# Rotating K and Q on VectorE straight from PSUM, with the order of loads, copies, sums and group scales changed in four stages

### Which function is being tuned?

```python
def _rope(x):
    ...
    freqs = jnp.repeat(freqs, 2, axis=-1)
    cos, sin = (jnp.cos(freqs), jnp.sin(freqs))
    x2 = x.reshape(*x.shape[:-1], DQ // 2, 2)
    rot = jnp.stack([-x2[..., 1], x2[..., 0]], axis=-1).reshape(x.shape)
    return x * cos + rot * sin
...
q = (hidden_states @ Wq).reshape(N, t, H, DQ).transpose(0, 2, 1, 3)     # H 16, DQ 128
k = (hidden_states @ Wk).reshape(N, t, G, DQ).transpose(0, 2, 1, 3)     # G 4
v = (hidden_states @ Wv).reshape(N, t, G, DV).transpose(0, 2, 1, 3)
q = _rope(q)
k = _rope(k)
...
scores = jnp.einsum('bhtd,bhsd->bhts', q, k) + _alibi(t)[None]
scores = 30.0 * jnp.tanh(scores / math.sqrt(DQ) / 30.0)
probs = jax.nn.softmax(jnp.where(causal, scores, -jnp.inf), axis=-1)
ctx @ Wo + bo
...
scale = jnp.clip(jnp.mean(jnp.abs(w_g), axis=-1, keepdims=True), 1e-08, None)
q = jnp.clip(jnp.round(w_g / scale), -1, 1)
...
x = x + attention(_layernorm(x))
x = x + ffn(_layernorm(x))
```

### What was edited?

The columns of each head of Wk and Wq are reordered, so that the even dims come out on partitions 0 to 63 and the odd ones on 64 to 127, and the sine table has its sign folded in. The copy on ScalarE and the permutation on TensorE are gone for K and for Q: VectorE multiplies the PSUM bank by cosine, and forms the sine product in two half products, each read from the other partition half. The load of Wv waits for one more x tile and has a semaphore for each quarter. The copies of the transposed tiles stand ahead of the statistics of later tiles while t < 0. In attention the spread of a group's inverse stands behind the values' product of one block earlier (`m - 3` for `m - 4`), and the 64 magnitude sums go with blocks 12, 14, ..., 138 where they went with 0, 2, ..., 126. In the Wo stage each item's magnitudes, parts, sum and ternary step come one to two steps sooner, and the ternary step of item 6 moves there from the start of the feed-forward part.

```diff
-    ang = pos[None, :] * np.repeat(inv, 2)[:, None]
+    ang = pos[None, :] * np.tile(inv, 2)[:, None]
     cos_fm = np.cos(ang).astype(np.float32)
     sin_fm = np.sin(ang).astype(np.float32)
+    sin_fm[64:] = -sin_fm[64:]
 
...
+    halves = np.concatenate([np.arange(0, 128, 2), np.arange(1, 128, 2)])
+    wk = np.ascontiguousarray(np.asarray(ins["Wk"], dtype=np.float32).reshape(16, 128, 4, 128)[..., halves].transpose(1, 2, 0, 3))
     wv = np.ascontiguousarray(np.asarray(ins["Wv"], dtype=np.float32).reshape(16, 128, 512).transpose(1, 0, 2))
-    wq = np.ascontiguousarray(np.asarray(ins["Wq"], dtype=np.float32).reshape(16, 128, 16, 128).transpose(2, 1, 0, 3))
+    wq = np.ascontiguousarray(np.asarray(ins["Wq"], dtype=np.float32).reshape(16, 128, 16, 128)[..., halves].transpose(2, 1, 0, 3))
     bo_fm = np.ascontiguousarray(np.asarray(ins["bo"], dtype=np.float32).reshape(128, 16))
...
-        g.wait_ge(s["xt_ld1"], 32)
+        g.wait_ge(s["xt_ld0"], 48)
         for i in range(4):
             g.dma_start(out=sb["wvb"][:, i * 2048:(i + 1) * 2048],
-                        in_=ap["wv"][:, i * 2048:(i + 1) * 2048]).then_inc(s["wv_ld"], 16)
+                        in_=ap["wv"][:, i * 2048:(i + 1) * 2048]).then_inc(s[f"wv_ld{i}"], 16)
 
...
@@ -392,6 +383,8 @@
     def kv_act(self, a):
         s, sb, NT = self.s, self.sb, self.NT
         for t in range(-6, NT + 1 + self.VLAG):
+            if t < 0:
+                self.act_copies(a, t + 4)
             if 0 <= t + 5 < NT:
                 u = t + 5
                 b = 4 * (u % 2)
@@ -406,19 +399,8 @@
                 a.wait_ge(s["v_mm"], n + 1)
                 a.activation(out=sb["vtm"][:, n * 512:(n + 1) * 512], in_=self.v_bank[n % 2],
                              func=AF.Copy).then_inc(s["v_ev"], 1)
-            if 0 <= t < NT:
-                a.wait_ge(s["k_mm"], t + 1)
-                if t >= 2:
-                    a.wait_ge(s["kro_rot"], t - 1)
-                    a.wait_ge(s["kro_t1"], t - 1)
-                a.activation(out=sb[f"kraw{t % 2}"][:], in_=self.k_bank[t % 2],
-                             func=AF.Copy).then_inc(s["kro_raw"], 1)
-            if 0 <= t + 4 < NT:
-                u = t + 4
-                src = self.tp[0][:].rearrange("p (k n) -> p k n", n=128)
-                a.wait_ge(s["tp0"], u + 1)
-                a.copy(out=self.q_in_tile(u)[:, 0:8, :], in_=src[:, :, 0:32]).then_inc(s["qi_ev"], 1)
-                a.copy(out=self.lnfm_tile(u)[:, 0:8, :], in_=src).then_inc(s["tpe0"], 1)
+            if t >= 0:
+                self.act_copies(a, t + 4)
             if 0 <= t + 6 < NT:
                 u = t + 6
                 b = 4 * (u % 2)
@@ -428,6 +410,16 @@
                 a.wait_ge(s["ln_ln"], u + 1)
                 a.activation(out=sb["lsc"][:, b + 2:b + 3], in_=sb["lsc"][:, b + 1:b + 2], func=AF.Exp,
                              scale=-0.5).then_inc(s["ln_rs"], 1)
+
+    def act_copies(self, a, u):
+
+        s, sb = self.s, self.sb
+        if not 0 <= u < self.NT:
+            return
+        src = self.tp[0][:].rearrange("p (k n) -> p k n", n=128)
+        a.wait_ge(s["tp0"], u + 1)
+        a.copy(out=self.q_in_tile(u)[:, 0:8, :], in_=src[:, :, 0:32]).then_inc(s["qi_ev"], 1)
+        a.copy(out=self.lnfm_tile(u)[:, 0:8, :], in_=src).then_inc(s["tpe0"], 1)
...
                 pe.wait_ge(s["tpe1"], 4 * ch + 4)
                 if t >= 2:
-                    pe.wait_ge(s["kro_raw"], t - 1)
+                    pe.wait_ge(s["kro_t1"], t - 1)
+                    pe.wait_ge(s["kro_t2"], t - 1)
                 for dc in range(16):
                     mm = pe.matmul(self.k_bank[t % 2], sb["wkb"][:, g * 2048 + dc * 128:g * 2048 + dc * 128 + 128],
                                    lnfm[:, dc * 512:(dc + 1) * 512], start=(dc == 0), stop=(dc == 15))
@@ -466,22 +459,14 @@
                     tr.then_inc(s[f"tp{j}"], 1)
             if t >= self.VLAG:
                 n = t - self.VLAG
-                if n == 0:
-                    pe.wait_ge(s["wv_ld"], 64)
                 if n >= 2:
                     pe.wait_ge(s["v_ev"], n - 1)
                 for dc in range(16):
+                    if n == 0 and dc % 4 == 0:
+                        pe.wait_ge(s[f"wv_ld{dc // 4}"], 16)
                     mm = pe.matmul(self.v_bank[n % 2], self.lnfm_tile(n)[:, dc, :], sb["wvb"][:, dc * 512:(dc + 1) * 512],
                                    start=(dc == 0), stop=(dc == 15))
                 mm.then_inc(s["v_mm"], 1)
-            if 0 <= t < NT:
-                if t == 0:
-                    pe.wait_ge(s["c_ld"], 80)
-                pe.wait_ge(s["kro_raw"], t + 1)
-                if t >= 2:
-                    pe.wait_ge(s["kro_t2"], t - 1)
-                pe.matmul(self.r_bank[t % 2], sb["rot_pt_sb"][:], sb[f"kraw{t % 2}"][:],
-                          start=True, stop=True).then_inc(s["kro_rot"], 1)
 
     def kv_dve(self, v):
         s, sb, NT = self.s, self.sb, self.NT
@@ -491,9 +476,12 @@
                 ch, g = n // 4, n % 4
                 at = g * 4096 + ch * 512
                 v.wait_ge(s[f"cs_ld{ch % 2}"], 32 * (ch // 2 + 1))
-                self.dve_rope(v, "kro_", n, sb[f"kraw{n % 2}"][:], self.r_bank[n % 2],
+                v.wait_ge(s["k_mm"], n + 1)
+                self.dve_rope(v, "kro_", n, self.k_bank[n % 2],
                               sb[f"csb{ch % 2}"][:], sb[f"ssb{ch % 2}"][:], sb["rt1"][:], sb["rt2"][:],
                               sb["kfm"][:, at:at + 512])
+            if t < 0:
+                self.dve_copies(v, t + 4)
             if 0 <= t + 6 < NT:
                 u = t + 6
                 b = 4 * (u % 2)
@@ -508,12 +496,8 @@
                 v.wait_ge(s["ln_mv"], u + 1)
                 v.tensor_scalar(sb["lsc"][:, b + 1:b + 2], sb["lsc"][:, b + 1:b + 2], LN_EPS, None,
                                 ALU.add).then_inc(s["ln_ve"], 1)
-            if 0 <= t + 4 < NT:
-                u = t + 4
-                src = self.tp[1][:].rearrange("p (k n) -> p k n", n=128)
-                v.wait_ge(s["tp1"], u + 1)
-                v.tensor_copy(out=self.q_in_tile(u)[:, 8:16, :], in_=src[:, :, 0:32]).then_inc(s["qi_ev"], 1)
-                v.tensor_copy(out=self.lnfm_tile(u)[:, 8:16, :], in_=src).then_inc(s["tpe1"], 1)
+            if t >= 0:
+                self.dve_copies(v, t + 4)
             if 0 <= t + 6 < NT:
                 u = t + 6
                 b = 4 * (u % 2)
@@ -521,15 +505,25 @@
                 v.scalar_tensor_tensor(sb["lsc"][:, b + 3:b + 4], sb["lsc"][:, b:b + 1], -1.0,
                                        sb["lsc"][:, b + 2:b + 3], ALU.mult, ALU.mult).then_inc(s["ln_nb"], 1)
 
-    def dve_rope(self, v, R, n, raw, rot, cos, sin, t1, t2, out):
+    def dve_copies(self, v, u):
+
+        s, sb = self.s, self.sb
+        if not 0 <= u < self.NT:
+            return
+        src = self.tp[1][:].rearrange("p (k n) -> p k n", n=128)
+        v.wait_ge(s["tp1"], u + 1)
+        v.tensor_copy(out=self.q_in_tile(u)[:, 8:16, :], in_=src[:, :, 0:32]).then_inc(s["qi_ev"], 1)
+        v.tensor_copy(out=self.lnfm_tile(u)[:, 8:16, :], in_=src).then_inc(s["tpe1"], 1)
+
+    def dve_rope(self, v, R, n, raw, cos, sin, t1, t2, out):
+
 
         s = self.s
-        v.wait_ge(s[R + "raw"], n + 1)
         if n:
             v.wait_ge(s[R + "out"], n)
         v.tensor_mul(t1, raw, cos).then_inc(s[R + "t1"], 1)
-        v.wait_ge(s[R + "rot"], n + 1)
-        v.tensor_mul(t2, rot, sin).then_inc(s[R + "t2"], 1)
+        v.tensor_mul(t2[0:64], raw[64:128], sin[64:128])
+        v.tensor_mul(t2[64:128], raw[0:64], sin[0:64]).then_inc(s[R + "t2"], 1)
         v.wait_ge(s[R + "t1"], n + 1)
         v.wait_ge(s[R + "t2"], n + 1)
         view = (lambda x: x) if out.ndim == 2 else (lambda x: x.rearrange("p (k n) -> p k n", n=128))
@@ -559,43 +553,24 @@
             g.dma_start(out=sb[f"wqh{h % 3}"][:],
                         in_=ap["wq"][h * 128:(h + 1) * 128, :]).then_inc(s[f"wq_ld{h % 3}"], 16)
 
-    def q_act(self, a):
-        s, sb = self.s, self.sb
+    def q_pe(self, pe):
+        s, sb = self.s, self.sb
+        pe.wait_ge(s["c_ld"], 64)
+        pe.wait_ge(s["kro_t1"], self.NT)
+        pe.wait_ge(s["kro_t2"], self.NT)
+        pe.wait_ge(s["qi_ev"], 2 * self.NT)
         for n in range(32):
-            a.wait_ge(s["q_mm"], n + 1)
+            h, tc = n // 2, n % 2
+            pe.wait_ge(s[f"wq_ld{h % 3}"], 16 * (h // 3 + 1))
             if n >= 2:
-                a.wait_ge(s["qro_rot"], n - 1)
-                a.wait_ge(s["qro_t1"], n - 1)
-            if n == 0:
-                self.after_kv(a)
-            a.activation(out=sb[f"qraw{n % 2}"][:], in_=self.k_bank[n % 2],
-                         func=AF.Copy).then_inc(s["qro_raw"], 1)
-
-    def q_pe(self, pe):
-        s, sb = self.s, self.sb
-        pe.wait_ge(s["kro_raw"], self.NT)
-        pe.wait_ge(s["qi_ev"], 2 * self.NT)
-        for n in range(33):
-            h, tc = n // 2, n % 2
-            if n < 32:
```

(126 more changed lines are left out.)

### Where does the old version spend its time?

One profiled execution on the slowest core, in us unless ns is written; L12 is line 12 of the kernel. 1 busy time (PEld: TensorE's weight loads), 2 busy tenths in 40 slices (PEclk: granted clock), 3 DMA queues, 4 the chain that ended last, 5 costly groups with the idle time before them and its releaser, 6 DMA issues.

```text
span 2594.9 us, 40217 instructions; the slowest of 8 cores (2584.4 to 2594.9 us)
## 1 busy us (share of the span) xinstructions
PE 2370.0 (91%) x13956; PEld 1072.7 (41%) x13956; DVE 1679.7 (65%) x2248; ACT 1571.8 (61%) x1264; POOL 350.3 (14%) x428
## 2 busy tenths in 40 slices
PE   1999998778777778998999999999999999999999
PEld 1555443333322223433444444444444444444444
DVE  3777254577777652358777777777777776665664
ACT  3655212479999996443666666666666666564552
POOL 0000000000000000001322222222222221000000
PEclk9999998799999999999999999999999999999999
DMA  8444143333444333863244444444444447655640
GB/s 197 164 148 144 35 96 60 64 66 66 82 74 75 64 65 78 194 151 54 45 71 69 71 69 71 68 70 70 67 73 68 69 73 136 129 106 108 128 98 33
DMA packets 63269, 231.54 MB, mean 89 GB/s; under 512 B 7776, under 2 KB 8160, under 8 KB 58976
## 3 DMA queue, kind: packets, MB, share of 16 engines
q0 software_dynamic: 42624, 155.21, 36.6%
q1 hardware_dynamic: 20448, 73.76, 8.1%
HBM read 367.35 MB, written 16.78 MB: 148 GB/s over the span
## 4 chain that ended last, share of the span: by engine, by line
PE 72%; ACT 10%; issue 9%; DVE 5%; DMA 3%; POOL 0%; DVEq 0%; ACTq 0%; POOLq 0%; SPq 0%
PE pq L1239 24%; PE pq L1300 17%; ACT p4b L768 7%; PE pf4t L1239 6%; PE pq L587 4%; PE pq L451 4%; PE pq L936 4%; PE pf5t L474 2%; PE pf4t L474 2%; PE pf7t L1130 2%; ACT u L757 2%; DMA xt<-x_all 1%; PE pq L649 1%; DVE part L825 1%; PE psS L1149 1%
## 5 line engine op out<-in xcount | busy, mean ns | idle before, releaser
L1239 PE MATMUL pq<-ln2x,slots 128*128 128x512 bf16 x1968 | 523.0, 381 | 11.6 <-DVE ln2x L1041 11.5
L1239 PE MATMUL pq<-ln2x,slotsb 128*128 128x512 bf16 x1280 | 338.6, 379 | 0.1
L1300 PE MATMUL pq<-hn,slots 128*128 128x512 bf16 x1472 | 319.7, 379 | 0.0
L1115 ACT ACTIVATE ab<-slots 128x2048 bf16<-128x2048 bf16 x122 | 232.4, 1905 | 134.2 <-DVE slots L1199 80.5
L757 ACT ACTIVATE u<-pq 128x2048 f32<-128x2048 f32 (+1 forms) x144 | 250.0, 1736 | 74.2 <-PE pq L654 48.5
L1196 DVE TENSOR_TENSOR ab<-ab,sc 128x2048 bf16<-128x2048 bf16 x192 | 277.4, 1445 | 20.0
L1239 PEld LDWEIGHTS pq<-ln2x,slots 128*128 128x128 bf16 x1968 | 189.1, 98 | 230.0 <-issue 26.5
L1359 ACT ACTIVATE sqb<-hn 128x512 bf16<-128x512 bf16 x128 | 80.7, 631 | 317.1 <-DVE hn L1379 223.4
L1194 DVE TENSOR_TENSOR ab<-ab,th 128x2048 bf16<-128x2048 bf16 x192 | 239.3, 1246 | 25.6 <-DVE th L1172 25.3
L768 ACT ACTIVATE p4b<-u 128x2048 bf16<-128x2048 f32 (+1 forms) x144 | 253.3, 1760 | 0.0
L1117 ACT ACTIVATE slots<-slots 128x2048 bf16<-128x2048 bf16 x122 | 233.2, 1912 | 11.7 <-ACT ab L1115 0.7
(11 more groups left out here) (140 smaller groups left out, 3103.9 us busy)
## 6 DMA issues: line engine op xcount, KB each, us to landing
slots<-w POOLq DMA_DIRECT2D x122, 512.0 KB, 5.2
slotsb<-w POOLq DMA_DIRECT2D x70, 512.0 KB, 5.2
xt<-x_all SPq DMA_DIRECT2D x32, 1024.0 KB, 5.1
aw<-w POOLq DMA_DIRECT2D x64, 512.0 KB, 6.2
wqh<-wq POOLq DMA_DIRECT2D x16, 512.0 KB, 5.1
xt_own<-xt_own SPq DMA_DIRECT2D x16, 512.0 KB, 8.6
x1s<-x SPq DMA_DIRECT2D x16, 512.0 KB, 7.8
x1l<-x1s SPq DMA_DIRECT2D x16, 512.0 KB, 7.0
```

The lines of the kernel that those rows point to most:

```text
L1115: a.activation(out=ab, in_=w, func=AF.Abs).then_inc(s["q_abs"], 1)
L1239: mm = pe.matmul(self.f1_out(m, tc), self.slot(m)[:, dc * 128:(dc + 1) * 128], self.half("ln2x", dc, tc), start=(dc == 0), stop=(dc == 15))
L1300: mm = pe.matmul(self.f2_bank[2 * (d % 2) + tc], w[:, k * 128:(k + 1) * 128], hn[:, hc * OWN + tc * 512:hc * OWN + tc * 512 + 512], start= ...
```

### How long did it take before?

| | us |
|---|---|
| median of 3 runs (2594.41 to 2641.78) | 2597.12 |
| the profiled execution, its time / its span on the slowest core | 2596.79 / 2594.9 |
| TensorE busy (share of the span) | 2370.0 (91%) |
| VectorE busy | 1679.7 (65%) |
| ScalarE busy | 1571.8 (61%) |
| the eight cores' spans | 2584.4 to 2594.9 |

### What happened to the run time?

| | before | after |
|---|---|---|
| median, us (6 runs each) | 2597.16 | 2556.16 |
| the profiled execution, its time / its span, us | 2596.79 / 2594.9 | 2554.80 / 2553.3 |
| TensorE / VectorE / ScalarE busy, us | 2370.0 / 1679.7 / 1571.8 | 2347.1 / 1727.4 / 1536.1 |

What follows compares the result with a forecast made beforehand. TensorE was taken to bound the K/V, Q, output projection and feed-forward stages, ScalarE most of attention. Terms 23 + 12 + 16 + 3 = 54 gave 2597 - 54 = 2543 us, range 2522 to 2565.

Steps and rivals of the forecast that it cites:

- the rotation: K/V and Q stages: 64 rotations leave TensorE, at 0.36 us each worth 23 us.
- the third one, in attention: First twelve blocks of attention: earlier spread and six sums leaving gain 16 us of ScalarE's 27 idle ones.
- VectorE's extra pass: K/V and Q tiles: three products for two, 0.68 us each; VectorE's 6.7 us per K/V tile stays below TensorE's 7 to 8.5.
- the way to a slower kernel that it named: K/V stage: cross-half reads or PSUM cosine products take three times as long, about 2610 us; chance of slower 0.03.
- That two banks suffice: K/V and Q stages: with VectorE's work per tile below TensorE's 7 to 8.5 us, two banks should suffice.
- Start-up: Before the first K matmul: copies first and Wv one tile later start it near 45 us, not 61.66; 12 us kept.
- The give-back: Start-up: some of the earlier first K matmul is lost as the next tiles and Wv arrive; 12 us kept.
- The earlier spread: Attention's short groups: spread one score product sooner, part of the 16 us together with six sums leaving.
- nothing comes in the long groups: Attention's long groups: ScalarE is the limit, so no gain there.
- Wo and feed-forward: Wo stage, TensorE idle about 15 us of 240: earlier ternary steps, one fewer before the second normalization, may give 3 us.

### Why was the prediction right in direction and range, and 13 us too hopeful?

The forecast was 54 us less, 2543 us in a range from 2522 to 2565; 41 us less were measured, 2556 us. The likelier of its two main outcomes, faster by over 2% with a chance of 0.53, did not come: it was 1.5%. Its sum had the rotation as the largest term, and the largest that was measured is the third one, in attention.

- **The main cause of the gain is the move of VectorE's magnitude sums out of the short groups of attention.** With the sums alone put back at blocks 0 to 126 the kernel took 2573.9 us for 2556.2. A short group is one chain over VectorE, TensorE and ScalarE: the group's softmax sums are copied and inverted, the inverse is spread, the result scaled, and the next group waits behind it. In the group that was read in that kernel a 3.6 us magnitude sum stood between the spread and the scaling, and 3.1 us of it were waited for. The forecast gave attention's first blocks 16 us for the sums and an earlier spread together, from 27 us of ScalarE's idle time in a 50 us window; blocks 0 to 12 gained 17.8 us and attention as a whole 21. That term was right in size, and in mechanism as to the sums; the spread is told below.
- **The step that failed is the size of the rotation, the first term: 23 us forecast, 8 measured.** With the rotation alone changed the kernel took 2588.6 us for 2596.6. The forecast put 0.36 us on each rotation, a little under a row of the start-up stretch in which the rotation took 0.38 us and the next K tile began 0.45 us after it. That was a matmul with a gap behind it. In the steady stream the next began 0.22 us after the rotation, K tiles were 8.02 us apart before and 7.80 after, and 64 times 0.22 are 14 us and not 23. A duration of 0.38 us in a row is latency, in part overlapped by the neighbours, and is not what goes away with the instruction. The Trainium skill, TensorE: Matmul & The Clock Gate, section Single matmul latency, gives (398 + N) / 2.4 ns for one matmul, which makes an estimate of 379 ns for 512 columns, as the rows have it; its section Back-to-back issue gap gives 216 ns for the gap by itself and about 131 ns for a sustained stream of weight loads and matmuls. The trace shows the 216 ns and not the 131: 32 Q tiles of 16 such pairs took 112.0 us with 1.2 us of waiting, 0.216 us each.
- **VectorE's extra pass was not free, though the forecast put it at nothing.** A half product of 64 partitions takes the 0.69 us of a full one, as the forecast had assumed, and the steady stream ran at TensorE's 7.80 us per K tile; so the way to a slower kernel that it named, products three times as long, did not come. The Trainium skill, VectorE: DVE Perf Modes, section on the TRN2 errata, gives a fp32 tensor_tensor add as (N + 151) / 0.96 ns, 691 ns for 512 elements per partition, with no term for partitions; the trace agrees for products of both shapes, here with one operand in PSUM. Off the path in the steady stage, the pass counts in two places. VectorE paced the first K tiles (the statistics of x tiles start 6.86 us apart there, for 6.03 before), which put the first V matmul 1.7 us later (84.4 for 82.75, medians of the cores) when the rotation alone was changed; 0.8 us of that were there at the first K matmul already, ahead of any rotation. And the third Q tile now waits 1.2 to 4.3 us for a PSUM bank that VectorE can't release before its cosine and sine tables are loaded. On the core with the longest wait the granted clock was 0.58 in the 8 us around the wait's end and the Q stage took 117.5 us, as long as before the change (117.1): all that the rotation gave in that stage was gone there. With one product in place of two halves, which leaves out their exchange, the first V matmul came 1.6 us sooner, the wait fell to 0.3 to 2.6 us, and the median core took some 4 us less (2545.5 to 2547.2 us for 2550.2 to 2552.5); the slowest core's time was too scattered to confirm that. That two banks suffice was right in the steady stream and wrong at the Q stage's first tiles.
- **Start-up: 12 us forecast, 6.2 measured** (with the old start-up put back 2562.4 us). The first K matmul did come near the forecast 45 us, at 46.46, 15 us sooner. The give-back had been foreseen and undersized. What sets the pace there is the arrival of x tiles beside Wv's four loads: with Wv held two tiles longer the wait moved from x tile 6 to x tile 8. The median core then took some 3 us less (2547.4 to 2549.0 us), but the slowest core's time stayed, 2556.7 us.
- **The earlier spread brought nothing in sum.** Put back, the kernel took 2555.8 us. By the medians of the cores it is worth 5.0 us in blocks 0 to 12 and costs 3.1 in blocks 12 to 24 and 4.3 in blocks 50 to 120, where ScalarE has no gap but the one that the late score product makes. The forecast said that nothing comes in the long groups; a cost there it did not see. The spread's effect hangs on the sums: with the sums still at the early blocks, attention took 550.3 us with the earlier spread and 558.9 without (and without the new start-up), with the sums moved 534.2 and 532.3. So the move of the sums is worth 16.1 us beside the earlier spread and 26.6 beside the old one.
- **Wo and feed-forward: 3 us forecast.** From the first feed-forward matmul to the end, 1441.3 us became 1437.8 (medians of the cores). The kernel with the rotation alone, which has the old order of ternary steps, took 1441.4 there, and the five other variants, which have the new one, 1437.6 to 1438.0. In the Wo stage itself no gain shows: 141.9 us before, 139.7 after, and 137.9 with the rotation alone and the old order. TensorE's wait for the second normalization at its first weights went from 11.5 to 8.4 us. That the ternary step of item 6 is the reason was not tried by itself.

The terms as measured one at a time are 17.7 + 8 + 6.2 + 0 + 3.4 = 35 of 41 us. About 6 us are not assigned. Putting the sums or the spread back alone undercounts the two together: attention took 558.9 us with both at their old places and 534.2 with both moved, 24.7 us, where one at a time gives 16.1 and -1.9. That is more than the 6 us, so it may be all of them; no run put just these two back together, and the scatter between cores at the Q and Wo stages was not measured apart.

### What carries over to other kernels?

Price an instruction that leaves a busy engine by the distance between the starts of its neighbours in the steady stream, with it and without it, not by its duration or by a row from the start-up. When work moves to another engine, ask what that engine's data waits for: a buffer that it now frees may be freed by its slowest input, here a table load. Optional work on an engine that is only 65% busy can still cost more than anything else in the change (17.7 us here) if it stands inside a short chain; place it by the length of the chain around it.

### What did the runs show of the hardware?

VectorE reads a PSUM bank across partition halves at full pace: the product from partitions 64 to 127 into 0 to 63 took 0.69 us, the one the other way 0.68, and one product straight through 0.69. The cost of a half is that of a whole, so splitting a product in two doubles it.

TensorE's granted clock fell with a wait of a few us in the Q stage of the changed kernel, where TensorE had been busy ahead of it, on some cores and not on others: with a wait of 4.3 us its mean was 0.58 of full speed in the window from 318 to 326 us (core 3), with 2.6 us 0.79 (core 4), with 3.3 us 1.00 (core 1) and with 1.2 us 1.00 (core 0); from 326 us on it was 0.99 or 1.00 on all four. On core 3 it was 0.50, the lower of its two levels (1.2 and 2.4 GHz), from 320 to 326 us, and matmuls started 0.43 us apart for 0.216. Such a wait can cost more than its length: core 3's Q stage took 5.5 us more than core 0's (117.5 for 112.0), and its wait was 3.1 us longer.

A sustained stream of weight load and 128x512 bf16 matmul ran at 0.216 us a pair, no faster, at the full clock.
